# Second half of the stacked rows repacked in the expert stage; relative tiles from the sixth block on

### What is the reference?

```python
xn = layernorm(x)
# attention, 16 heads of 16, per batch and head
scores = q @ k.T
scores += einsum("ld,lrd->lr", q, dist_emb[l - r + 255])   # relative part of q
scores += einsum("rd,lrd->lr", k, dist_emb[l - r + 255])   # relative part of k
ctx = softmax(scores / 4) @ v
s = layernorm(ctx @ Wo + bo + xn) * ln_gamma + ln_beta
# mixture of experts, top 2 of 8
n = layernorm(xn, g1, be1); x1 = xn + n + (n @ mix_w + mix_b)
n = layernorm(x1, g2, be2); w = top2(softmax(n @ router_w))
y = sum(w[e] * (silu(n @ w1[e] + b1[e]) @ w2[e] + b2[e]) for e in chosen)
out = x + s * silu(x1 + y)
```

### Which lines change?

Routing now repacks the first half alone: even batches by ScalarE, odd ones by VectorE. The second half goes to the expert stage: VectorE copies three, three and two batches ahead of its work in the first three blocks, SyncE loads them and stores the result, and only then goes on to the tiles. The buffer for it lies where `rel_tile` and the outputs of the tiles lie later, so ScalarE's first copy of a k unit waits for the stores. The units of the relative tiles are spread over blocks 5 to 39 instead of 0 to 39. The first k and q rows are loaded ahead of the stores.

```diff
+FIRST_REL = 5
+REPACKS = (3, 3, 2)
 # route, sync
-            for b in range(B):
-                load(0, b)
-            load(1, 0)
-            load(1, 1)
-            store_rows(0)
-            for b in range(2, B):
-                load(1, b)
-            store_rows(1)
-            sp.wait_ge(s_bs, 16 * LT)
+            for b in range(B - 2, B):
+                repack_done(sp, b)
+            for i in range(2):
+                dst = t["stack"][i].rearrange("q d l h -> (q d) l h")
+                sp.dma_start(dst, by_row[:, i * TILE:(i + 1) * TILE]).then_inc(s_bs, 16)
+            sp.wait_ge(s_bs, 16 * 2)
 # route, scalar
-            repack(1, 0)
-            repack(1, 3)
-            repack(1, 6)
 # route, vector
-            repack(1, 1)
-            repack(1, 2)
-            repack(1, 4)
-            repack(1, 5)
-            repack(1, 7)
             finish()
 # experts
+        by_head = [sb(f"late_by_head{i}", [KS, H, 2 * TILE], BF16) for i in range(2)]
+        with nc.sbuf_tensor("late_by_row", [KS, 2 * TILE, BH], BF16) as by_row:
+            pass
         def due(jb, spot):
-            x, total, spots = jb * SPOTS + spot, TILES * 2 * UNITS, NBLK * SPOTS
+            x, total, spots = (jb - FIRST_REL) * SPOTS + spot, TILES * 2 * UNITS, (NBLK - FIRST_REL) * SPOTS
+            if jb < FIRST_REL:
+                return
 # experts, sync
+            for b in range(B):
+                after(sp, s_br, b - 1)
+                src = t["parts"].rearrange("q d h s -> (q d) h s")[:, b * H:(b + 1) * H, 2 * TILE:4 * TILE]
+                sp.dma_start(by_head[b % 2][:], src).then_inc(s_bh[b % 2], 16)
             for x in range(KRING):
                 load_k(x)
+            for p in range(PIECES):
+                load_q(0, p)
+            sp.wait_ge(s_br, B)
+            for i in range(2):
+                dst = t["stack"][2 + i].rearrange("q d l h -> (q d) l h")
+                sp.dma_start(dst, by_row[:, i * TILE:(i + 1) * TILE]).then_inc(s_bs, 16)
+            sp.wait_ge(s_bs, 16 * 2)
             for tile in range(TILES):
                 for p in range(PIECES):
-                    if tile == 0:
-                        load_q(0, p)
 # experts, scalar
                         act.wait_ge(s_kp, tile * UNITS + u + 1)
+                        if tile == 0 and u == 0:
+                            act.wait_ge(s_bs, 16 * 2)
 # experts, vector
+            def repack(b):
+                dve.wait_ge(s_bh[b % 2], 16 * (b // 2 + 1))
+                nc.vector.tensor_copy(by_row[:, :, b * H:(b + 1) * H], by_head[b % 2][:].rearrange("k h l -> k l h")).then_inc(s_br, 1)
             for jb in range(NBLK):
                 slot = jb % 2
+                for b in range(sum(REPACKS[:jb]), sum(REPACKS[:jb + 1])):
+                    repack(b)
                 for spot in range(4):
                     relative(jb, spot)
```

More of the change, by code:

```diff
@@ L451, in route, with repack_done, repacked @@
         block = ctx.enter_context(nc.Block())
[L453 to L462, removed]
+        def repack_done(eng, b):
+            eng.wait_ge((s_ba, s_bd)[b % 2], b // 2 + 1)
+        def repacked(b):
             return by_row[:, :, b * H:(b + 1) * H], by_head[b % 2][:].rearrange("k h l -> k l h")
@@ L467, in _ @@
         def _(sp):
-            def load(half, b):
+            for b in range(B):
                 if b >= 2:
[L470 to L473, removed]
+                    repack_done(sp, b - 2)
+                src = t["parts"].rearrange("q d h s -> (q d) h s")[:, b * H:(b + 1) * H, 0:2 * TILE]
                 sp.dma_start(by_head[b % 2][:], src).then_inc(s_bh[b % 2], 16)
-            def store_rows(half):
-                for b in range(B):
[L478 to L483, removed]
-                load(0, b)
-            load(1, 0)
-            load(1, 1)
-            store_rows(0)
-            for b in range(2, B):
-                load(1, b)
-            store_rows(1)
-            sp.wait_ge(s_bs, 16 * LT)
+            for b in range(B - 2, B):
[4 more added lines that the diff above has]
+            sp.wait_ge(s_bs, 16 * 2)
         @block.gpsimd
@@ L560, in exponents @@
                 nc.scalar.activation(pr[:], pr[:], ACT.Exp).then_inc(s_ex, 1)
[L562 to L566, removed]
+            def repack(b):
+                act.wait_ge(s_bh[b % 2], 16 * (b // 2 + 1))
+                nc.scalar.copy(*repacked(b)).then_inc(s_ba, 1)
             take_v(0)
             take_v(1)
-            repack(0, 0)
+            repack(0)
             take_v(2)
@@ L574, in _ @@
             take_turned(1)
-            repack(0, 2)
+            repack(2)
             take_v(4)
@@ L581, in _ @@
             take_v(6)
-            repack(0, 4)
+            repack(4)
             exponents(1)
@@ L586, in _ @@
             take_v(7)
-            repack(0, 6)
+            repack(6)
             exponents(2)
@@ L679, in place_pair, with repack @@
                 nc.vector.tensor_copy(slots[:, :, own], slot_f[:]).then_inc(s_slot, 1)
[L681 to L685, removed]
+            def repack(b):
+                dve.wait_ge(s_bh[b % 2], 16 * (b // 2 + 1))
+                nc.vector.tensor_copy(*repacked(b)).then_inc(s_bd, 1)
             def finish():
@@ L738, in _ @@
             normalized(1)
-            repack(0, 1)
+            repack(1)
             shift(0)
@@ L745, in _ @@
             normalized(2)
-            repack(0, 3)
+            repack(3)
             shift(1)
@@ L752, in _ @@
             normalized(3)
-            repack(0, 5)
+            repack(5)
             shift(2)
@@ L756, in _ @@
             place_pair(2)
-            repack(0, 7)
+            repack(7)
             shift(3)
@@ L870, in experts @@
         s_os = [sem(f"rel_stored{i}") for i in range(SRING)]
+        s_bh = [sem(f"late_by_head_loaded{i}") for i in range(2)]
+        s_br, s_bs = sem("late_by_row_ready"), sem("late_by_row_stored")
         block = ctx.enter_context(nc.Block())
```

### Where does the old version spend its time?

How to read it: one execution, slowest core, us unless ns; L and a number is a source line. 1 busy time by engine, 2 the same in 40 slices (tenths; PEclk the granted TensorE clock), 3 DMA queues, 4 the chain that set the end, 5 groups by cost and what they waited for, 6 DMA issues and landing times. The chain is left out here.

```text
span 2121.5 us, 32639 instructions
## 1 busy us (share of the span) xinstructions
PE 1641.8 (77%) x11256; PEld 1204.0 (57%) x11256; DVE 1129.5 (53%) x3008; ACT 1032.1 (49%) x2029; POOL 537.5 (25%) x628
## 2 busy tenths in 40 slices
PE   6758420089898899978899899858989989889881
PEld 3325320078787788767778788734555555555550
DVE  6666434213344444313444344447888887888860
ACT  3424304044343343443334344358887887887860
POOL 2343342200100000001010000053043644634534
PEclk9878655589999999979999999969999999999995
DMA  6574465688789678788887777589889989999831
GB/s 202 176 239 145 144 192 139 194 208 276 274 276 300 241 259 300 231 262 300 307 301 259 244 256 258 220 286 325 259 253 322 295 270 311 294 281 325 292 111 40
DMA packets 227380, 523.34 MB, mean 247 GB/s; under 512 B 37328, under 2 KB 83920, under 8 KB 221712
## 3 DMA queue, kind: packets, MB, share of 16 engines
q1 hardware_dynamic: 201856, 414.22, 60.3%
q0 software_dynamic: 24208, 98.65, 14.3%
q10 hardware_dynamic: 1152, 8.39, 1.0%
HBM read 371.27 MB, written 203.42 MB: 271 GB/s over the span
## 5 line engine op out<-in xcount | busy, mean ns | idle before, releaser
L986 DVE TENSOR_TENSOR rel_out<-rl,rel_tile 128x1024 f32<-128x1024 f32 x256 | 305.9, 1221 | 225.9 <-PE rl L1038 177.9
L1254 ACT ACTIVATE scores<-scores,row_least 128x512 f32<-128x512 f32 x512 | 365.6, 717 | 27.9 <-DVE row_least L1288 27.7
L1288 DVE CUSTOM_DVE_ANT_1 scores<-sc,rq 128x512 f32<-128x512 f32 x512 | 336.3, 687 | 33.6 <-issue 27.9
L1390 PE MATMUL pt<-ident,scores 128*128 128x128 f32 x2048 | 322.7, 281 | 34.0 <-ACT probsT L1259 17.5
L963 ACT COPY rel_tile<-rl 128x1024 f32<-128x1024 f32 x256 | 249.7, 1017 | 180.6 <-PE rl L1038 169.8
L1059 PE MATMUL up<-rowsT,w_b 128*128 128x256 f32 x1280 | 322.1, 396 | 3.3 <-DMA w_b<-in_w 3.3
L1072 PE MATMUL dn<-w_b,hid 128*128 128x256 f32 x1280 | 322.3, 396 | 0.0
L971 ACT ACTIVATE hid<-up,w_b 128x256 f32<-128x256 f32 x320 | 134.3, 471 | 375.5 <-PE up L1059 374.8
L1390 PEld LDWEIGHTS pt<-ident,scores 128*128 128x128 f32 x2048 | 250.4, 145 | 109.0 <-DVE probsT L1294 53.7
L1059 PEld LDWEIGHTS up<-rowsT,w_b 128*128 128x128 f32 x1280 | 237.9, 196 | 31.0 <-issue 3.6
L1072 PEld LDWEIGHTS dn<-w_b,hid 128*128 128x128 f32 x1280 | 239.4, 197 | 27.6
(11 more groups left out here) (186 smaller groups left out, 1654.4 us busy)
## 6 DMA issues: line engine op xcount, KB each, us to landing
scratch_rel<-rel_out SPq DMA_DIRECT2D x256, 512.0 KB, 4.5
rq<-scratch_rel SPq DMA_DIRECT2D x256, 512.0 KB, 6.5
krows_sb<-scratch_stack SPq DMA_DIRECT2D x768, 64.0 KB, 2.4
w_b<-in_w POOLq DMA_DIRECT2D x40, 1152.0 KB
w_b<-in_w POOLq DMA_DIRECT2D x40, 1028.0 KB
scratch_parts<-part SPq DMA_DIRECT2D x96, 128.0 KB
by_head<-scratch_parts SPq DMA_DIRECT2D x16, 768.0 KB, 5.8
scratch_stack<-by_row SPq DMA_DIRECT2D x4, 3072.0 KB, 25.4
```

The costliest lines, as they stand in the source:

```text
L986: nc.vector.tensor_tensor(out[n % SRING][:], rl[r][:].rearrange("p a (b s) -> p (a b) s", s=TILE), both[:, u * UN:(u + 1) * UN], ALU.add). ...
L1254: nc.scalar.activation(sm[j][:, i], sm[j][:, i], ACT.Exp, bias=least[:, j, i:i + 1], scale=-1.0, accum_out=es[:, g // 2 % 2, i, 2 * j + g ...
L1288: nc.vector.tensor_tensor_reduce(sm[j][:, i].rearrange("p (c s) -> p c s", c=LT), sc[i % 2][:].rearrange("p (c s) -> p c s", c=LT), rq[j][ ...
L1390: last = nc.tensor.transpose(pt[r % 2][:, i * P:(i + 1) * P], sm[n % HG][:, i, r * P:(r + 1) * P], ident[:])
```

### What were the times without the change?

| | before |
|---|---|
| median of 3 runs | 2111.92 us (2110.01 to 2112.20) |
| profiled execution: time, span | 2123.17 us, 2121.5 us |
| granted TensorE clock, mean | 0.888 of full |
| TensorE busy | 1641.8 us, 77% of the span |
| VectorE, ScalarE busy | 53%, 49% |
| up products, down products, busy | 322.1 us, 322.3 us |
| relative products of k, of q, busy | 151.6 us, 145.6 us |
| load of `by_head`, 768 KB, issue to landing | 5.8 us (median of 16) |
| store of `by_row`, 3072 KB, issue to landing | 25.4 us (median of 4) |
| 500 to 1100 us: TensorE busy, DMA share | 539 of 600 us, 0.79 and 0.83 |
| same stretch: VectorE busy | 228 of 600 us |

### Did it help?

Faster: a run takes 1.5% less time than it did.

| | before | after |
|---|---|---|
| median | 2112.06 us (2110.01 to 2112.53, 4 runs) | 2079.93 us (2075.96 to 2086.04, 4 runs) |
| ratio after/before | | 0.9845, 95% interval 0.9817 to 0.9873 |
| profiled execution: time, span | 2123.17 us, 2121.5 us | 2075.96 us, 2074.4 us |
| granted TensorE clock, mean | 0.888 | 0.899 |

The change makes the kernel 32 us faster. The two profiled spans differ by 47 us, since the first profiled execution of before was 11 us above its median. Its span is 2111.2 us. The profiled execution of after was the fastest of its four, so between these two spans 37 us are to be explained, against 32 us by the medians.

A forecast was written before the change was run, and what follows sets the result against it. Data movement was taken to bound the end of routing, TensorE the expert stage. 2112 - 42 (earlier experts) + 20 (10 of waits, 10 in the first blocks) = 2090 us, range 2070 to 2110.

The forecast's parts named there:

- Both terms: Experts start 42 us sooner as routing ends earlier; expert stage costs 20 us more, 10 in waits, 10 in first blocks.
- The step that set the gain: End of routing: clears begin near 335 us instead of 376, experts near 374 instead of 415.7; 42 us gained.
- nine and seven copies: Routing: the second half's chain of loads, nine and seven copies and two stores goes, and with it GpSimd's wait.
- TensorE's busy time stays: Expert stage: relative products, 145.1 and 136.7 us, are not more, only packed into 35 blocks instead of 40.
- The waits for k rows and freed outputs grow by 10 us: Expert stage: TensorE's waits, 68.5 and 20.7 us, grow about 10 us as transfers come 40/35 as densely.
- The first blocks cost 10 us more: Expert stage's first blocks: second-half loads compete with weights, the sixth block may wait for the stores; 10 us.
- The eight copies: First three expert blocks: VectorE's copies of about 4.7 us each, 38 us, mostly hide; rows may come some us late.
- The way to the other side: Expert stage: DMA engines saturate, waits grow 45 us, first tile waits 10 us for stores; about 2125 us; slower 0.10.

The follow-up runs named there:

- an ordinary profile of before: The kernel before, unchanged, run and profiled a second time; 2112.81 us, one run.

### Why was the prediction right, and which of its terms were off?

**The outcome.** Forecast were 2090 us, in a range of 2070 to 2110, and faster with a chance of 0.84; measured were 2079.93 us against 2112.06. The main cause of the gain is that the expert stage begins 68.4 us sooner (417.69 to 349.30 us, an ordinary profile of before against after), because the loads, copies and stores of the second half no longer end routing. Of this the expert stage gives back 31.4 us. Both terms were forecast in their direction, as 42 and 20 us; both were too small, by 26 and by 11 us. That the total came within 10 us of the forecast is partly luck, since these errors cancelled in part.

**The step that set the gain.** It said that GpSimd's clears, held up 41 us by the void rows, set the end of routing; that without the second half's work they would begin 41 us sooner and keep their length; and that their landing and 11.7 us up to the next block's first issue stay. That the clears end routing was right, before and after. What it took to stay did not stay. In the two first profiles the 66.4 us divide into 44.8 us earlier start of the clears (376.03 to 331.21), 11.7 us by which their issue is shorter (20.3 to 8.6 us), and 9.9 us less from their end to the first issue of the expert stage (19.4 to 9.5 us). Only the first part was in the sum. The last fits the landing of the clears, 10.4 to 14.8 us beside the stores of 3 MB and 2.1 to 2.6 us without them. The 11.7 us were no fixed step: they were SyncE's wait for the others once its own stores had landed, 23.9 us in the changed kernel and 0.2 us where the clears alone were made early.

**The rival that the forecast did not name.** The stores of the second half were nearly as late as the clears. With the void rows computed early and all repacking left in routing, the clears were issued by 349.1 us, and yet the experts began at 403.2, only 14.5 us sooner; the kernel took 2098.4 us against 2109.7. Taking the second half out of routing as well gives the other 53.9 us. The forecast counted the chain of the second half as gone, so this does not break its sum; but it gave the void rows the whole gain, which they do not give alone. It also counted nine and seven copies as removed; those are the copies of both halves, and the second half has eight, five on VectorE and three on ScalarE.

**TensorE's busy time stays.** Nearly: 853.4 and 857.4 us in the expert stage. These 4.0 us were not in the sum.

**The waits for k rows and freed outputs grow by 10 us.** Right in kind, and the size depends on what stands beside. With the units over 35 blocks and all repacking left in routing, these waits grew from 85.2 to 110.0 us, and the kernel became 41 us slower (2150.5 against 2109.7). Of the 34.0 us that this added to the stage, 16.5 came from the first tile, whose q loads stood between its k loads in one queue: with the q loads ahead, 2128.6 us against 2116.5 on another chip and a stage of 975.5 us. The changed kernel has the q loads ahead too, so spreading should cost it the remaining 17.5 us; without its late repacking its stage is indeed 15.6 us longer than before's (973.6 against 958.0), 10.2 us of it in these waits. In the changed kernel itself the costs overlap: beside the one wait for the stores its waits for k rows and freed outputs are only 3.4 us above before's, less than the 10 forecast. So this term was not what made the stage longer than forecast.

**The first blocks cost 10 us more.** The forecast named two ways, loads beside the weights and the sixth block's wait for the stores. Both came, and the second is the larger: one wait of 18.3 us, and the first transposes 4.7 us later. These 23 us against 10 are the term of the cost that was mis-sized. Without the late repacking the changed kernel took 2056.0 us, 24 us less by medians and 15.8 us less in the stage. The eight copies hid behind TensorE but for 2.6 us of rows that came late.

**Why the stores were late.** Their last copy ended at 410.3 us and they were issued at 432.9, behind 66 small loads. Yet another order alone does not remove the wait: with the stores first the kernel took 2093.1 us, since the loads behind them took 28.5 us to issue instead of 8.5, and TensorE stood 19.8 us for k rows in the same place. This suggests that these blocks lack time for 6.3 MB of stores and 4.3 MB of first rows ahead of the sixth block, all on one queue; no run gave them more time or a second queue, so it is not shown.

**The way to the other side.** It was that denser relative traffic saturates the DMA engines and adds 45 us of waits. The waits grew by 24.8 us with the units pressed together and the old order of issues, and by 15.7 us with the q loads ahead. That the waits grow with the packing is shown; that the DMA engines saturate is not: their mean busy share in the stage fell from 0.80 to 0.76 and 0.77 in these two kernels, and is 0.82 in the changed one. With only the 14.5 us that early void rows give alone, the 31.4 us that the expert stage gives back would have made the kernel slower.

### What carries over to other kernels?

When a stage ends with several engines idle, list every wait of the stage's end, not only the longest: removing a 41 us wait on one engine was worth 14.5 us alone, since the stores on another queue then ended the stage. A wait from one engine's sequencer to another's at the end of a stage is a race between them, not a fixed price. And work that is pressed into fewer blocks at the same TensorE time still costs, by the transfers beside it: here 17 us of the stage for 40 blocks' units in 35, or 34 us where the first q loads stand between the k loads in one queue.

### What did the runs show of the hardware that was not expected?

VectorE's copies of 96x4096 bf16 hold up GpSimd's issues of transfers. In the changed kernel's timeline (GpSimd, then VectorE, 384 to 412 us) the issue of a load of expert rows, 0.72 us elsewhere, lasts as long as the copy beside it, and so with a store of outputs:

```profile
393.23 4.88 POOL L908 DMA_DIRECT2D rows<-scratch_sorted  x1 [0.84 <-issue]
...
401.03 3.30 POOL L939 DMA_DIRECT2D scratch_ysorted<-yo  x1 [0.55 <-issue]
```

```profile
393.11 4.84 DVE L986 COPY late_by_row<-late_by_head 96x4096 bf16<-96x4096 bf16 x1 [0.89 <-DMA late_by_head<-scratch_parts]
...
399.38 4.80 DVE L986 COPY late_by_row<-late_by_head 96x4096 bf16<-96x4096 bf16 x1
```

The load's issue began 0.12 us after the copy and ended 0.16 us after it; that of the store ended 0.15 us after its copy. In all, GpSimd is busy 92.5 us in the expert stage instead of 77.2. In before, one scatter of 6.42 us began at 326.92 us beside a copy from 327.28 to 333.22, where the others took 0.97 us. The Trainium skill, in "SBUF — State Buffer", section "Who interferes with whom", says that VectorE in one of its two-port modes and GpSimd exclude each other for a whole instruction; these rows agree in the length of the hold-up, but which mode these copies run in no row shows. Here TensorE was not held up by it, as the rows are loaded two blocks ahead.

Sixteen clears took GpSimd 20.3 us to issue in before, with 1.3 to 1.9 us between pairs, and 8.59 us in the changed kernel, with none; with the void rows early alone, 12.73 us. Of the 12.73 us, one clear of 4.68 us beside a VectorE copy (342.16 to 346.86 us) is the excess; the median clear takes 0.54 us in all three kernels. They have no gaps in the kernels where they follow the last scatter at once. What fills the gaps in before no run isolates.

Loads of 64 KB behind two stores of 3 MB on the same queue were issued at 1.6 us each (18 in 28.45 us) instead of 0.5 us (18 in 8.51 us), and took a median of 12.6 us to land instead of 5.6 us. The slow issues end at 437.97 us, as the second store lands (28.7 us after its issue at 409.0). So here the issue itself slowed while the stores were under way, and everything behind it in that queue came later.
